# Weighting experts' results on the chip and adding them by an accumulating scatter to rows that hold the residual

### What is the reference?

```python
# layer 0: top 2 of 8 experts, weights by softmax over the two
down = einsum('edu,bseu->bsed', w_down, gelu(up)) + b_down
x = layernorm(x + sum_k weight_k * down[top_k])
# layer 1: the experts' block holds a residual of its own
eo = einsum('enh,ehd->end', silu(h), we2) + be2
y = xt + einsum('ne,end->nd', w, eo)
x = layernorm(x + y)          # so 2 x + the weighted sum
```

### What does the change do?

Each place_phase writes the residual rows to an HBM tensor, sums (layer 1: twice the rows, doubled on GpSimd first), and the 4096 weights to weight_rows, transposed by TensorE. In expert_phase GpSimd gathers the 128 weights of a tile by one more indirect DMA of 4 bytes a row, ScalarE scales the tile's result by them (a new tile, y_sum, lies between VectorE and ScalarE), and the scatter adds to sums instead of writing ys. combine_phase is gone: the experts' program of layer 1 loads sums, normalizes (statistics on VectorE, the scaling on ScalarE) and stores, with a buffer for every batch. paired_attention loads one row for each token instead of two, and only normalizes it.

```diff
+        k_rows = first.take(B * QT * D).rearrange("p (b t c) -> p b t c", b=B, t=QT)
+        k_stats = core.sb("k0_stats", [P, B, QT, 6])
+        k_moments = core.sb("k0_moments", [P, B, QT, 2])
+        k_var = core.sb("k0_var", [P, B, QT])
+        k_rstd = core.sb("k0_rstd", [P, B, QT])
+        k_loaded = [core.sem(f"k0_loaded{b}") for b in range(B)]
+        k_stats_ready, k_moments_ready, k_var_ready, k_rstd_ready, k_done = (core.sem(f"k0_{n}") for n in (
+            "stats_ready", "moments_ready", "var_ready", "rstd_ready", "done"))
...
                 def load_rows(b):
-                    wait_reuse(sp, k_norms[b % 2].summed, b // 2 * STEP)
-                    for k in range(TOPK):
-                        sp.dma_start(k_rows[:, b % 2, k, :, :], ys[b * S + k * N:b * S + k * N + S, :]
-                                     .rearrange("(t p) c -> p t c", p=P)).then_inc(k_loaded[b % 2], 16)
+                    sp.dma_start(k_rows[:, b, :, :], sums[b * S:(b + 1) * S, :].rearrange("(t p) c -> p t c", p=P))\
+                        .then_inc(k_loaded[b], 16)
 
                 load_rows(0)
                 load_rows(1)
-                load_rows(2)
                 load(0)
-                for b in range(3, B):
+                for b in range(2, B):
                     load_rows(b)
-                for norm in k_norms:
-                    sp.wait_ge(norm.summed, B // 2 * STEP)
-                    sp.wait_ge(norm.done, B // 2 * STEP)
+                sp.wait_ge(k_done, B)
...
                 def combined_rstd(pair):
-                    for norm in k_norms:
-                        norm.pool_rstd(nc, pool, pair * STEP, g.minus_half)
+                    for b in (2 * pair, 2 * pair + 1):
+                        pool.wait_ge(k_moments_ready, b + 1)
+                        nc.gpsimd.tensor_scalar(k_var[:, b, :], k_moments[:, b, :, 1], EPS, None, ALU.add)\
+                            .then_inc(k_var_ready, 1)
+                        pool.wait_ge(k_var_ready, b + 1)
+                        nc.gpsimd.tensor_tensor(k_rstd[:, b, :], k_var[:, b, :], g.minus_half[:, 0:QT], ALU.pow)\
+                            .then_inc(k_rstd_ready, 1)
...
-                act.wait_ge(k_loaded[0], TOPK * 16)
+                act.wait_ge(k_loaded[1], 16)
...
                 def combine(pair):
-                    weigh(2 * pair)
-                    weigh(2 * pair + 1)
-                    for n in range(2):
-                        k_norms[n].vector_scale(nc, dve, pair * STEP, g.x_all, (2 * pair + n) * STEP)
+                    for b in (2 * pair, 2 * pair + 1):
+                        dve.wait_ge(k_loaded[b], 16)
+                        for qt in range(QT):
+                            last = nc.vector.bn_stats(k_stats[:, b, qt, :], k_rows[:, b, qt, :])
+                        last.then_inc(k_stats_ready, 1)
+                        dve.wait_ge(k_stats_ready, b + 1)
+                        for qt in range(QT):
+                            last = nc.vector.bn_aggr(k_moments[:, b, qt, :], k_stats[:, b, qt, :])
+                        last.then_inc(k_moments_ready, 1)
+                    for b in (2 * pair, 2 * pair + 1):
+                        dve.wait_ge(k_rstd_ready, b + 1)
+                        for qt in range(QT):
+                            last = nc.vector.tensor_scalar(
+                                g.x_all[:, (b * QT + qt) * D:(b * QT + qt + 1) * D], k_rows[:, b, qt, :],
+                                k_moments[:, b, qt, 0:1], k_rstd[:, b, qt:qt + 1], ALU.subtract, ALU.mult)
+                        last.then_inc(k_done, 1)
...
-def place_phase(nc, g, tag, r):
+def place_phase(nc, g, tag, r, sums, weight_rows):
...
+            @block.gpsimd
+            def _(pool):
+                nc.gpsimd.memset(nothing[:, :], 0.0).then_inc(nothing_ready, 1)
+                if r.layer == 1:
+                    for b in range(B):
+                        rows = g.x_all[:, b * QT * D:(b + 1) * QT * D]
+                        nc.gpsimd.tensor_tensor(rows, rows, rows, ALU.add).then_inc(doubled, 1)
+
+            @block.sync
+            def _(sp):
+                sp.wait_ge(nothing_ready, 1)
+                sp.dma_start(weight_rows[TOPK * N:TOPK * N + P, :].rearrange("(o p) c -> o (p c)", o=1),
+                             nothing[:, :]).then_inc(r.weights_stored, 16)
+                if r.layer == 1:
+                    sp.wait_ge(doubled, B)
+                sp.dma_start(sums[N:N + P, :], g.x_all[:, 0:D]).then_inc(r.sums_stored, 16)
+                sp.dma_start(sums[0:N, :].rearrange("(t p) c -> p t c", p=P), fold(g.x_all[:, :], NT))\
+                    .then_inc(r.sums_stored, 16)
+                sp.wait_ge(weightsT_ready, 1)
+                sp.dma_start(weight_rows[0:TOPK * N, :].rearrange("(t p) c -> t (p c)", p=P), weightsT[:, :])\
+                    .then_inc(r.weights_stored, 16)
+                sp.wait_ge(r.weights_stored, 32)
...
+                pe.wait_ge(weights_ready, 1)
+                nc.tensor.transpose(weight_bank[0:TOPK * NT, 0:P], r.weights[:, :], g.ident[:, :])\
+                    .then_inc(weights_ps, 1)
...
+                act.wait_ge(weights_ps, 1)
+                nc.scalar.activation(weightsT[:, :], weight_bank[0:TOPK * NT, 0:P], ACT.Copy)\
+                    .then_inc(weightsT_ready, 1)
...
+                step(nc.vector.tensor_tensor(found[:, 0, :], copy[:, 0, :], copy[:, 1, :], ALU.add))
+                nc.vector.scalar_tensor_tensor(r.targets[:, :], copy[:, 2, :], spare[:, 1:2], found[:, 0, :],
+                                               ALU.mult, ALU.add)
...
-def expert_phase(nc, g, tag, r, b_down, x_rows, ys, func):
+def expert_phase(nc, g, tag, r, b_down, x_rows, sums, weight_rows, func, out):
...
+                def weigh(j):
+                    wait_reuse(pool, weight_loaded, j * 16)
+                    nc.gpsimd.tensor_copy(which[:, 0:1], r.results[:, bass.ds(j, 1)]).then_inc(which_ready, 1)
+                    pool.wait_ge(which_ready, j + 1)
+                    wait_reuse(pool, y_ready, j)
+                    pool.sem_inc(carrier, 1)
+                    pool.indirect_dma_start(out=weight[:, :], out_offset=None, in_=weight_rows[:, :],
+                                            in_offset=bass.IndirectOffsetOnAxis(ap=which[:, 0:1], axis=0))\
+                        .then_inc(weight_loaded, 16)
+
                 def scatter(j):
                     wait_reuse(pool, y_stored, j * 16)
-                    nc.gpsimd.tensor_copy(place[:, 0:1], r.results[:, bass.ds(j, 1)]).then_inc(place_ready, 1)
+                    nc.gpsimd.tensor_copy(place[:, 0:1], r.targets[:, bass.ds(j, 1)]).then_inc(place_ready, 1)
                     pool.wait_ge(place_ready, j + 1)
                     pool.wait_ge(y_ready, j + 1)
                     pool.sem_inc(carrier, 1)
-                    pool.indirect_dma_start(out=ys[:, :], in_=y[:, :], in_offset=None,
-                                            out_offset=bass.IndirectOffsetOnAxis(ap=place[:, 0:1], axis=0))\
-                        .then_inc(y_stored, 16)
+                    pool.indirect_dma_start(out=sums[:, :], in_=y[:, :], in_offset=None,
+                                            out_offset=bass.IndirectOffsetOnAxis(ap=place[:, 0:1], axis=0),
+                                            compute_op=ALU.add).then_inc(y_stored, 16)
 
                 for j in range(3):
                     gather(j)
+                weigh(0)
                 gather(3)
+                pool.wait_ge(r.sums_stored, 32)
                 scatter(0)
+                weigh(1)
                 with pool.Fori(1, ROUTED - 3) as j:
                     gather(j + 3)
                     scatter(j)
+                    weigh(j + 1)
                 for j in range(ROUTED - 3, ROUTED):
                     scatter(j)
+                    if j + 1 < ROUTED:
+                        weigh(j + 1)
                 pool.wait_ge(y_stored, ROUTED * 16)
+                if out is not None:
+                    for b in range(B):
+                        pool.wait_ge(moments_ready, b + 1)
+                        nc.gpsimd.tensor_scalar(var[:, b, :], moments[:, b, :, 1], EPS, None, ALU.add)\
+                            .then_inc(var_ready, 1)
+                        pool.wait_ge(var_ready, b + 1)
+                        nc.gpsimd.tensor_tensor(rstd[:, b, :], var[:, b, :], g.minus_half[:, 0:QT], ALU.pow)\
+                            .then_inc(rstd_ready, 1)
 
             @block.sync
             def _(sp):
                 sp.dma_start(bias_down[:, :], b_down.broadcast_to([P, E * D])).then_inc(bias_down_loaded, 16)
+                if out is not None:
+                    sp.wait_ge(y_stored, ROUTED * 16)
+                    for b in range(B):
+                        sp.dma_start(fold(result_rows[:, b * QT * D:(b + 1) * QT * D], QT),
+                                     sums[b * S:(b + 1) * S, :].rearrange("(t p) c -> p t c", p=P))\
```

(169 more changed lines are left out.)

### What did one profiled run look like?

The page is one execution under the profiler, slowest core; times in us unless marked ns, Lnnn a source line. Parts: engine busy times, 40 slices in busy tenths (PEclk is TensorE's granted clock), DMA queues, the critical chain, the costliest instruction groups (busy, mean ns, idle before and its releaser), DMA issues. The chain is left out here.

```text
span 2181.7 us, 37723 instructions
## 1 busy us (share of the span) xinstructions
PE 1591.2 (73%) x9274; PEld 1045.4 (48%) x9275; DVE 1385.0 (63%) x4509; ACT 799.4 (37%) x1710; POOL 679.4 (31%) x903
## 2 busy tenths in 40 slices
PE   5979999579999947856565666566554258999990
PEld 4855555446776624433333333333332155666760
DVE  2544444444444435899999999999999443444436
ACT  1214444111111103747575757575765221111110
POOL 1321111023223214234444444444543402323221
PEclk9999999689999965878686868786765578999995
DMA  7400000311111124000000000000020051011103
GB/s 261 149 5 11 10 10 6 117 41 33 32 34 33 30 87 154 6 1 7 1 6 1 6 1 6 1 6 1 6 116 1 0 198 49 31 34 34 31 29 116
DMA packets 57878, 92.69 MB, mean 42 GB/s; under 512 B 5968, under 2 KB 47760, under 8 KB 57232
## 3 DMA queue, kind: packets, MB, share of 16 engines
q1 hardware_dynamic: 40944, 61.70, 8.1%
q0 software_dynamic: 7488, 20.46, 3.0%
q10 hardware_dynamic: 9312, 9.18, 1.4%
HBM read 74.81 MB, written 16.52 MB: 42 GB/s over the span
## 5 line engine op out<-in xcount | busy, mean ns | idle before, releaser
L1453 PE MATMUL c_t<-ident,c_prob 128*128 128x128 f32 x512 | 113.0, 360 | 305.8 <-POOL c_prob L1252 305.7
L1940 DVE MATCH_REPLACE8 w_up<-c_top,w_up 128x256 f32<-128x256 f32 x768 | 308.2, 408 | 1.6 <-issue 1.5
L1252 POOL TENSOR_TENSOR c_prob<-w_up,c_prob 128x512 f32<-128x512 f32 x128 | 162.6, 1270 | 447.6 <-ACT c_prob L1809 447.6
L2441 ACT ACTIVATE e_hid<-e_raw 128x512 f32<-128x512 f32 x156 | 98.3, 630 | 529.7 <-DVE e_raw L2471 529.7
L1936 DVE MAX8 c_top<-w_up 128x8 f32<-128x256 f32 x768 | 286.5, 413 | 3.3 <-DVE c_top L1936 3.2
L2391 PE MATMUL e_u<-w_up,e_xgT 128*128 x624 | 285.6, 601 | 1.9 <-DVE e_xgT L2451 1.4
L2412 PE MATMUL e_yb<-w_down,e_hidT 128*128 x1248 | 282.5, 379 | 1.1 <-DVE e_hidT L2459 1.1
L2412 PEld LDWEIGHTS e_yb<-w_down,e_hidT 128*128 128x128 f32 x1248 | 231.2, 190 | 30.7 <-issue 2.5
L1453 PEld LDWEIGHTS c_t<-ident,c_prob 128*128 128x128 f32 x512 | 72.9, 179 | 349.1 <-POOL c_prob L1252 291.5
L2471 DVE TENSOR_TENSOR e_raw<-e_u,r_bias_up 128x512 f32<-128x512 f32 x156 | 107.9, 692 | 147.3 <-PE e_u L2391 147.3
L1809 ACT ACTIVATE c_prob<-w_up,c_neg_max 128x256 f32<-128x256 f32 x256 | 115.8, 500 | 193.0 <-DVE w_up L1940 192.9
(11 more groups left out here) (315 smaller groups left out, 2841.1 us busy)
## 6 DMA issues: line engine op xcount, KB each, us to landing
w_up<-in_L_up SPq DMA_DIRECT2D x16, 1024.0 KB, 14.1
w_down<-in_L_down SPq DMA_DIRECT2D x16, 1024.0 KB, 12.0
r_bias_up<-in_L_b_up SPq DMA_DIRECT2D x2, 4096.0 KB, 18.6
c_cT<-in_ctxT SPq DMA_DIRECT2D x16, 256.0 KB, 2.7
x_rows<-x_all SPq DMA_DIRECT2D x2, 2048.0 KB, 8.9
w_down<-ys SPq DMA_DIRECT2D x16, 256.0 KB, 3.0
k_rows<-ys ACTq DMA_DIRECT2D x16, 256.0 KB, 2.8
x_all<-in_x ACTq DMA_DIRECT2D x1, 2048.0 KB, 13.0
```

The lines of the kernel that those rows point to most:

```text
L1252: nc.gpsimd.tensor_tensor(prob[:, u % 2, :, :], kept[:, u % 2, :, :], prob[:, u % 2, :, :], ALU.subtract).then_inc(c_p_ready, 1)
L1453: last = nc.tensor.transpose(t_bank[:, c:c + P], prob[:, u % 2, h, kt * P:(kt + 1) * P], g.ident[:, :])
L1940: last = nc.vector.match_replace(rest[:, u % 2, h, :], top8[:, u % 2, h, r, :], src[h], NEG)
L2441: nc.scalar.activation(hid[:, c * 512:(c + 1) * 512], raw[:, c * 512:(c + 1) * 512], func)\
```

### What were the times without the change?

| | before |
|---|---|
| median of 3 runs | 2184.01 us (2182.69 to 2188.93) |
| the profiled execution, its time | 2183.49 us |
| its span | 2181.7 us |
| TensorE matmul busy | 1591.2 us (73%) |
| VectorE busy | 1385.0 us (63%) |
| ScalarE busy | 799.4 us (37%) |
| GpSimd busy | 679.4 us (31%) |
| indirect DMA: gathers, scatters | 78 and 78, 1.0 us of GpSimd each |

### What happened to the run time?

The kernel now needs 1.5% less time.

| | before | with the change |
|---|---|---|
| median | 2183.35 us (2182.04 to 2188.93) | 2152.02 us (2146.79 to 2156.37) |
| ratio, 95% interval | | 0.9851 (0.9821 to 0.9880) |
| profiled execution, its time and span | 2183.49 and 2181.7 us | 2146.79 and 2145.0 us |

The account below looks back on a forecast made before the run. VectorE was taken to set the time at layer 1's end: -31 us there, 0 in the loop, net 0 from layer 0 (3 gained, 2 lost) and placing (+1), from 2183.35 us before to 2153 us, between 2145 and 2165.

Parts of the forecast that it names:

- The end: Layer 1, from the experts' last result to the end of the span: some 27 us instead of 58.0, so -31.
- ScalarE's weighting and the scatter's landing: First term of layer 1's end: about 5 us, with 2.4 us for a plain landing and some more for the addition.
- the first load: Term of layer 1's end: 3.5 us from the load's issue to its use.
- the statistics of eight batches: Term of layer 1's end: 2 MB arriving about as fast as VectorE takes statistics, 1.5 us a batch, 12 us in all.
- the rest: Last term of layer 1's end: the last batch's rstd, scaling and store, about 7 us.
- The loop: Expert tiles of about 8 us: scaling fits ScalarE's idle 5.64 us, landings up to three times 2.4 us cost nothing; 0.
- the 10 us at which the forecast saw a slower kernel: Slower case: scatter landing only after 10 us makes each of 78 tiles wait about 2 us more, +156 - 31, 2309 us.
- The placing phases: Both layers' placing phases grow by 1 us, their stores of sums hidden behind VectorE's small steps.
- the stores of sums: In the two placing phases: hidden behind 25 us of VectorE's small steps; the phases grow by 1 us.
- Layer 0: Gains little: shorter combinations between the next program's steps may give 3 us, the slower scatter takes 2 back.
- The wait for ScalarE's issues: After layer 0, the start of the next program also waits for weights that ScalarE issues, so layer 0 gains little.
- The term that carries the result: The shorter end of layer 1, some 27 us instead of 58.0, so -31.

### Why the time came out as predicted, and which terms did not

The main cause. The kernel became 31.3 us faster (2183.35 to 2152.02 us, ratio 0.9851, 0.9821 to 0.9880) because the end of layer 1 shrank from 58.0 us to 25.2 us, counted from the last expert result to the end of the span. Taking the accumulating scatter away from layer 1 alone, with the last norm and the stores left in the experts' program, made that end 44.2 us and the kernel 2164.6 us. So of the 32.8 us gained there, 19.0 come with the scatter that weights and adds ahead of time, and 13.8 with the merged program: the boundary between blocks, a buffer for every batch, and scaling on ScalarE. Read from the traces, the 19.0 are 19.5 us of weighting on VectorE and some 2.8 us by which GpSimd's drain (an instruction at the end of each block, 7.21 us there) held up the end, less 3.3 us by which VectorE starts sooner behind a plain scatter. In the 13.8, VectorE starts 7.5 us sooner after the last result (6.6 us instead of 14.1), its chain is 10.1 us shorter (29.6 instead of 39.8), and the stretch behind it is 3.8 us longer; how much of the chain is the buffers' and how much the scaling's was not tried. Setting the last norm in a block of its own, with the accumulating scatter kept, cost 2.4 to 2.6 us.

The end, forecast as 27 us instead of 58.0, so -31: right, 25.2 us and -32.8. Its terms erred both ways, by 0.7 to 2.1 us each. For ScalarE's weighting and the scatter's landing 5 us were put; it took 7.1 us (2119.85 to 2126.98). In the last tile there is no tile left to hide the gather of weights: it is issued behind the scatter of the tile before, and ScalarE waits for it until 2121.91, 2.1 us after the result; the accumulating scatter then lands 3.8 us after its issue. For the first load 3.5 us were put, and it took 2.8 us; for the statistics of eight batches 12 us, and they took 10.2 us; for the rest 7 us, and it took 5.1 us.

The loop, forecast at no cost: right. From layer 1's first to its last expert result it took 300.3 us before and 299.9 us after. ScalarE's idle time of 5.64 us in a tile took in the 0.51 us, and a landing of 3.8 us is far below the 10 us at which the forecast saw a slower kernel.

The placing phases, forecast at +1 us for both layers: wrong in layer 1. The step that failed is that only the stores of sums were looked at, hidden behind VectorE's small steps, and GpSimd's doubling of the rows was put at nothing. It stopped VectorE's chain: an instruction of 0.19 us took 6.96 us, and the way to layer 1's first expert result grew by 8.2 us. Layer 0's placing, which doubles nothing, kept its time (48.6 us from its first top-8 to its first expert result before, 48.5 to 49.0 after). With nothing changed but the doubling moved to ScalarE, 7.3 us of the 8.2 were gone and the kernel took 2144.4 us, 9.2 us less than the unaltered change beside it. That the stores of sums stay hidden was right: with them still there the way was 78.2 us, 77.3 before. The Trainium skill, "SBUF — State Buffer", section "SBUF: two separate sides", says that VectorE, in an instruction with two SBUF inputs, and GpSimd, in one that reads SBUF, share a pair of ports as an exclusive lock: whichever starts first has it for the whole instruction, and the other fully blocks. The trace agrees, and shows more: VectorE got no turn between GpSimd's additions of 1.0 us each, from the second to the eighth.

Layer 0, forecast at about nothing (3 us gained by shorter combinations, 2 lost to the slower scatter, and a start that waits for weights whose loads ScalarE issues): wrong the other way. From its last expert result to the last top-8 of the attention it took 943.5 us in the one trace of before, and 935.0 to 939.2 us in five traces of kernels with the changed layer 0.

- The first tile of the next program came 5.5 to 5.9 us sooner behind the last result. In the first trace with the change the scatter landed 4.0 us later after that result (7.2 us instead of 3.2), but the change of blocks fell from 8.1 us (landing at 774.3, first instructions at 782.4) to 3.0 us (775.2 to 778.2), mostly because GpSimd's drain at the end of the block took 1.61 us instead of 6.43, and from there to the tile it took 5.9 us instead of 10.6, with the first batches only to be normalized. The forecast had no term for the drain; that is the step that failed here.
- The wait for ScalarE's issues was foreseen rightly: TensorE then stood 4.9 us until such a weight had landed. From the first tile to the first top-8 it took 82.7 us before, at a granted clock of 0.62. At the same 0.62 it took 88.0 and 88.2 us in two of the five traces, so that the earlier start was all but used up (104.5 us from the last result to the first top-8 before, 104.1 and 104.2 there). In the three others the clock was 0.64 to 0.66, it took 84.3 to 84.7 us, and some 4 us were left: by these rows they go with the clock and not with the change.
- From the first to the last top-8, where VectorE is busy 97% of the time, it took 3.9 to 4.8 us less, though its work there is the same (816.95 us busy before, 816.37 us in the first trace with the change): it waited less. The granted clock there was 0.74 before and 0.76 to 0.77 in all five. What ended those waits sooner, the change or the clock, was not tried.

So the forecast of 2153 us met 2152 us partly by luck. The term that carries the result was sized rightly, within 2 us. But a loss of 8.2 us in layer 1's placing and a gain elsewhere, 6.7 us by the medians (31.3 less 32.8 plus 8.2), were both missed and nearly cancelled. In the traces it lies mostly in layer 0, 4.3 to 8.5 us, and about 4 us of the larger figure go with the granted clock. The trace of the fastest execution shows 36.7 us less, of which 3.1 us lie ahead of layer 0's experts, where the router's logits ran at a granted TensorE clock of 0.59 against 0.50; the second trace of the change, at 0.50, is 1.9 us longer there than before.

### What carries over to other kernels?

Weighting and adding on the way into memory paid here because the engine that would do it later stood alone on the path, and it cost nothing in the loop, where a landing of 3.8 us was over in half of a tile's 8 us; price the last round on its own, for there nothing hides. Before work is moved to an engine "beside" the critical one, look whether the two can run at the same time at all: eight additions on GpSimd cost VectorE 7 us here, and the same work on ScalarE cost it nothing. When a total comes out right, check the terms by stretches: here a loss of 8 us and a gain of about 7 hid each other. And compare stretches at the same granted clock before a difference is put down to the change.

### What did the runs show of the hardware that was not expected?

- An accumulating indirect scatter of 128 rows of 1 KB kept GpSimd busy 1.63 us and landed after 3.8 us; the plain one took 1.00 us and 2.4 us. A gather of 128 times 4 bytes cost GpSimd as much as one of 128 rows, 1.0 us, and landed after 2.5 us.
- GpSimd's drain at the end of a block took 6.43 us where the block's scatters were plain and 1.60 to 1.61 us where they accumulated and GpSimd also gathered weights (2.38 us with the norm's small instructions in the same block). In the run with plain scatters in layer 1 and the norm in the same block it took 7.21 us although the last scatter had landed over 30 us earlier, and that program ended 6.8 us after ScalarE's last instruction (2158.50 to 2165.33), against 4.0 us with the change. So the drain's length does not come from waiting for the landing; what it waits for, and whether the addition or the gathers of weights shorten it, stays open.
- GpSimd's back-to-back additions held a VectorE subtraction of two SBUF inputs for seven additions on end (6.96 us instead of 0.19), while VectorE's top-8 instructions, one input each, ran beside them undisturbed (1.19 us for 16 with and without the additions).
